# Layer 1 in four passes over the image, with one product for the rows of dt, B and C

### Which function is being tuned?

```python
xn = _ln(xh, norm_w, norm_b)
p = xn @ w_in.T
x1, x2 = (p[..., :C], p[..., C:])
u = x1 @ ssm_in_w.T
xss, z = (u[..., :C], u[..., C:])
z = silu(z); xss = silu(xss)
xd = einsum('bhwd,kcd->bhwkc', xss, x_proj_w)        # k = 4 groups
dtr, Bv, Cv = xd[..., :12], xd[..., 12:20], xd[..., 20:]
dt = softplus(einsum('bhwkr,kdr->bhwkd', dtr, dt_w) + dt_b)
bc = sum(Bv * Cv, axis=-1)
gain = sum(bc[..., None] * dt + Ds, axis=-2)         # over k
y = _ln(xss * gain, out_norm_w, out_norm_b) * z
s = y @ ssm_out_w.T
return x + transpose(s * silu(x2) @ w_out.T)
```

### What was edited?

Layer 1 becomes four passes over all 8 chunks of an image: the first norm (its result goes to `ys`), the three products with their silu (`xss`, `z` and `sx2` for the whole image stay in SBUF), the dt pass with the gain, and the second norm with the last two products. B, C and dt rows come from one product with 128 output rows, which one ScalarE instruction copies; the row of ones for the bias comes from that instruction's bias. Banks and buffers rotate by chunk. The sum that the next layer starts with (`scan_start`) moves from DVE at the end to ScalarE, chunk by chunk. The weights that only layer 1 needs are one tensor, loaded in the phase ahead, beside `l1_w`, which that phase holds already.

```diff
-def ln_root(act, S, r, banks, rstd, eps):
-
-    act.preload_act_table_set("natural_log_exp_and_others")
+def ln_root(act, S, r, banks, rstd, eps, load=True):
...
+    if load:
+        act.preload_act_table_set("natural_log_exp_and_others")
...
+                sp.dma_start(extra, t.inp["l1_extra"]).then_inc(G.next_weights, 16)
+                sp.wait_ge(G.next_weights, 16)
...
+    dtw = extra[0:K * DTR1 + 1, 0:K * C].rearrange("p (k c) -> p k c", k=K)
+    pick = extra[64:64 + K * DS1, 0:K * HC].rearrange("p (k c) -> p k c", k=K)
+    one_at = extra[:, K * C:K * C + 1]
+    ddp = extra[0:HC, K * C + 1:K * C + 1 + 2 * K]
...
+    xss, z, sx2 = (halves(cv.take(HC, 2 * L), L) for _ in range(3))
+    xc = take_pair(cv, 2, 3)
+    ez = xc
+    term = take_pair(cv, 2, 3)
+    sq, rstd = term[0:2], [term[2][:, m, :] for m in range(2)]
+    bc = [cv.take(128, T)[64:64 + K * DS1, :] for _ in range(2)]
...
+    conv_bank = lambda j: (6, 0, 2, 4)[j % 4]
+    dt_bank = lambda d: 2 * (d % 2)
+    spread_bank = lambda d: 4 + d % 2
+    rows_bank = lambda i: 6 + i % 2
+    CONVS = (wu[:, :, 0:C], wu[:, :, C:2 * C], wx2)
...
+                def mean1(i):
+                    if i >= 3:
+                        pe.wait_ge(A.ln_centered, i - 2)
+                    ln_mean(pe, A, bank(i % 3), w["mean"], chunk(xs, i))
+
+                mean1(0)
+                mean1(1)
                 for h in range(2):
...
+                    pe.wait_ge(A.ln_out, i + 1)
+                    for m in range(3):
+                        j = 3 * i + m
+                        if j == 1:
+                            pe.wait_ge(A.ln_centered, NCH)
+                            pe.wait_ge(A.ln_std, NCH)
+                        if j >= 4:
+                            pe.wait_ge(G.conv_done, j - 3)
+                        conv192(pe, ps, (conv_bank(j), conv_bank(j) + 1), CONVS[m], chunk(ys, i)).then_inc(G.conv_made, 1)
+
+                def project(i):
+                    if i >= 2:
+                        pe.wait_ge(G.rows_copied, i - 1)
+                        pe.wait_ge(G.bc_done, i - 1)
+                    for h in range(2):
+                        mm = pe.matmul(ps[:, rows_bank(i), :], xr[:, h, :], chunk(xss, i)[:, h, :], start=h == 0, stop=h == 1)
+                    mm.then_inc(G.rows_made, 1)
+
+                def dt_of(i, k):
+                    d = K * i + k
+                    if k == 0:
+                        pe.wait_ge(G.rows_copied, i + 1)
+                    if d >= 2:
+                        pe.wait_ge(G.dt_done, d - 1)
+                    for h in range(2):
+                        mm = pe.matmul(bank(dt_bank(d) + h), dtw[:, k, h * HC:(h + 1) * HC], rows[i % 2][0:K * DTR1 + 1, :],
+                                       start=True, stop=True)
+                    mm.then_inc(G.dt_z, 1)
+
+                def spread(i, k):
+                    d = K * i + k
+                    if k == 0:
+                        pe.wait_ge(G.bc_done, i + 1)
+                    if d >= 2:
+                        pe.wait_ge(G.term_done, 2 * (d - 1))
+                    pe.matmul(bank(spread_bank(d)), pick[:, k, :], bc[i % 2], start=True, stop=True).then_inc(G.bc_spread, 1)
+
+                pe.wait_ge(G.conv_done, 3 * NCH - 2)
+                project(0)
+                pe.wait_ge(G.conv_done, 3 * NCH)
+                for i in range(NCH):
+                    dt_of(i, 0)
+                    dt_of(i, 1)
+                    if i + 1 < NCH:
+                        project(i + 1)
+                    spread(i, 0)
+                    dt_of(i, 2)
+                    spread(i, 1)
+                    dt_of(i, 3)
+                    spread(i, 2)
+                    spread(i, 3)
+
+                def mean2(i):
+                    if i >= 2:
+                        pe.wait_ge(M.ln_centered, i - 1)
+                    pe.wait_ge(G.y_done, i + 1)
+                    ln_mean(pe, M, bank(6 + i % 2), w["mean"], chunk(ys, i))
+
+                def variance2(i):
+                    if i >= 2:
+                        pe.wait_ge(M.ln_std, i - 1)
+                    ln_variance(pe, M, i, bank(4 + i % 2), w["mean"], sq[i % 2])
+
+                def last_conv(i):
+                    pe.wait_ge(G.s_done, i + 1)
+                    pe.wait_ge(G.x_done, i)
+                    conv192(pe, ps, (2, 3), wo, chunk(sx2, i)).then_inc(G.o_made, 1)
+
+                pe.wait_ge(G.rows_copied, NCH)
+                pe.wait_ge(G.bc_done, NCH)
+                mean2(0)
+                mean2(1)
+                pe.wait_ge(G.term_done, 2 * K * NCH)
+                variance2(0)
+                for i in range(NCH):
+                    if i + 2 < NCH:
+                        mean2(i + 2)
+                    if i + 1 < NCH:
+                        variance2(i + 1)
+                    pe.wait_ge(G.yz_done, i + 1)
+                    pe.wait_ge(G.s_done, i)
+                    conv192(pe, ps, (0, 1), so, chunk(z, i)).then_inc(G.out_made, 1)
+                    if i:
+                        last_conv(i - 1)
+                last_conv(NCH - 1)
...
+                def square(S, i):
+                    if i >= 2:
+                        act.wait_ge(S.ln_var, i - 1)
+                    ln_square(act, S, i, xc[i % 3], sq[i % 2])
+
+                def root(S, i, at):
+                    if i >= 2:
+                        act.wait_ge(S.ln_normed, i - 1)
+                    ln_root(act, [S], i, [bank(at)], [rstd[i % 2]], t.eps, load=i == 0)
+
+                square(A, 0)
+                for i in range(NCH):
+                    if i + 1 < NCH:
+                        square(A, i + 1)
+                    root(A, i, 3 + i % 3)
+                    if i:
+                        ln_bias(act, A, i - 1, xc[(i - 1) % 3], w["b"], chunk(ys, i - 1))
+                    if i < 2:
+                        act.wait_ge(G.wu_made, i + 1)
+                        act.activation(wu[:, i, :], ps[0:HC, 6 + i, 0:2 * C], ACT.Copy).then_inc(G.wu_ready, 1)
+                ln_bias(act, A, NCH - 1, xc[(NCH - 1) % 3], w["b"], chunk(ys, NCH - 1))
+
+                for i in range(NCH):
+                    for m, out in enumerate((xss, z, sx2)):
+                        j = 3 * i + m
+                        act.wait_ge(G.conv_made, j + 1)
+                        act.activation(chunk(out, i), two(conv_bank(j)), ACT.Silu).then_inc(G.conv_done, 1)
+
+                def copy_rows(i):
+                    act.wait_ge(G.rows_made, i + 1)
+                    if i >= 2:
+                        act.wait_ge(G.dt_z, K * (i - 1))
+                        act.wait_ge(G.bc_done, i - 1)
+                    act.activation(rows[i % 2], ps[:, rows_bank(i), :], ACT.Identity, bias=one_at).then_inc(G.rows_copied, 1)
+
+                copy_rows(0)
+                for i in range(NCH):
                     for k in range(K):
+                        d = K * i + k
+                        act.wait_ge(G.dt_z, d + 1)
+                        if d >= 3:
+                            act.wait_ge(G.term_done, 2 * (d - 2))
+                        act.activation(ez[d % 3], two(dt_bank(d)), ACT.Softplus).then_inc(G.dt_done, 1)
+                        if k == 1 and i + 1 < NCH:
+                            copy_rows(i + 1)
+
+                def scan_start(i):
+                    act.wait_ge(G.x_done, i + 1)
+                    for h in range(2):
+                        act.activation(chunk(ys, i)[:, h, :], chunk(xs, i)[:, h, :], ACT.Identity, scale=dsum2[:, h:h + 1])\
+                           .then_inc(G.init_done, 1)
+
+                act.wait_ge(G.dsum2_done, 1)
+                act.wait_ge(G.gain_done, (K - 1) * NCH)
+                square(M, 0)
+                root(M, 0, 4)
+                square(M, 1)
+                ln_bias(act, M, 0, xc[0], w["ob"], xc[0])
+                for i in range(NCH):
+                    if i + 1 < NCH:
+                        root(M, i + 1, 4 + (i + 1) % 2)
+                    if i + 2 < NCH:
+                        square(M, i + 2)
+                    if i + 1 < NCH:
+                        ln_bias(act, M, i + 1, xc[(i + 1) % 3], w["ob"], xc[(i + 1) % 3])
+                    if i:
+                        scan_start(i - 1)
+                scan_start(NCH - 1)
...
+                def term_of(i, k):
+                    d, n = K * i + k, (K - 1) * i + k - 1
+                    out = term[n % 3] if k else chunk(ys, i)
+                    v.wait_ge(G.dt_done, d + 1)
+                    v.wait_ge(G.bc_spread, d + 1)
+                    if k and n >= 3:
+                        v.wait_ge(G.gain_done, n - 2)
+                    for h in range(2):
+                        v.tensor_tensor(out[:, h, :], ez[d % 3][:, h, :], bank(spread_bank(d)), ALU.mult)\
+                         .then_inc(G.term_done, 1)
+
+                def y_of(i):
+                    v.wait_ge(G.gain_done, (K - 1) * (i + 1))
+                    for h in range(2):
```

(219 more changed lines are left out.)

38 lines of the change are left out of this document (removed).

### Where does the old version spend its time?

The page is one execution under the profiler, slowest core; times in us unless marked ns, Lnnn a source line. Parts: engine busy times, 40 slices in busy tenths (PEclk is TensorE's granted clock), DMA queues, the critical chain, the costliest instruction groups (busy, mean ns, idle before and its releaser), DMA issues. The chain is left out here.

```text
span 31701.6 us, 155505 instructions
## 1 busy us (share of the span) xinstructions
PE 21864.5 (69%) x40992; PEld 5726.7 (18%) x40992; DVE 22793.5 (72%) x11912; ACT 14161.4 (45%) x17217; POOL 20794.0 (66%) x5013
## 2 busy tenths in 40 slices
PE   7777477774777747777477774777747777477774
PEld 1121111211112111121111211112111121111211
DVE  7848678486784857848578485784867848678486
ACT  5535255352553525535255352553525535255352
POOL 6839378393783937839378393783937839378393
PEclk8878688786887868878688886887868878688786
DMA  4525345253452534525345253452534525345253
GB/s 112 121 49 130 74 113 120 51 129 75 112 119 51 130 76 110 119 51 129 76 111 119 53 130 75 110 118 52 128 75 112 120 50 130 76 111 119 51 128 75
DMA packets 1063979, 3083.26 MB, mean 97 GB/s; under 512 B 326904, under 2 KB 345496, under 8 KB 1053872
## 3 DMA queue, kind: packets, MB, share of 16 engines
q1 hardware_dynamic: 1063088, 3073.31, 43.1%
HBM read 1280.32 MB, written 165.22 MB: 46 GB/s over the span
## 5 line engine op out<-in xcount | busy, mean ns | idle before, releaser
L723 DVE TENSOR_TENSOR_SCAN arena<-ps,arena 128x1024 f32<-128x1024 f32 x6144 | 13947.2, 2318 | 973.6 <-ACT ps L651 973.5
L760 POOL TENSOR_TENSOR arena<-arena 128x2048 f32<-128x2048 f32 x3072 | 13855.3, 4526 | 1042.1 <-ACT arena L660 1030.3
L565 PE MATMUL ps<-arena,scan_consts 128*32 128x512 f32 x24576 | 12001.3, 659 | 3337.5 <-POOL arena L760 3334.9
L651 ACT ACTIVATE ps<-arena 128x1024 f32<-128x1024 f32 x6144 | 6813.5, 1110 | 6779.5 <-DVE arena L723 6774.4
L706 DVE TENSOR_TENSOR arena<-ps,arena 128x2048 f32<-128x2048 f32 x2048 | 4692.6, 2291 | 1944.1 <-ACT ps L636 1939.6
L565 PEld LDWEIGHTS ps<-arena,scan_consts 128*32 128x32 f32 x24576 | 2648.5, 120 | 13000.2 <-issue 8091.1
L752 POOL TENSOR_TENSOR arena<-arena 128x2048 f32<-128x2048 f32 x1024 | 4636.1, 4527 | 315.8 <-DMA arena<-arena 254.1
L549 PE MATMUL ps<-xs,arena 96*128 96x512 f32 (+1 forms) x4096 | 2975.8, 880 | 899.0 <-DVE arena L706 866.7
L740 POOL TENSOR_TENSOR arena<-arena,xs 96x1024 f32<-96x1024 f32 x512 | 1339.0, 2616 | 2088.8 <-ACT arena L621 2088.8
L636 ACT ACTIVATE ps<-arena 128x1024 f32<-128x1024 f32 x2048 | 2075.8, 1014 | 1153.3 <-DMA arena<-arena 1152.7
L1027 POOL TENSOR_TENSOR arena<-arena 96x1024 f32<-96x1024 f32 x192 | 445.9, 2341 | 3089.5 <-DVE arena L1118 3089.5
(11 more groups left out here) (116 smaller groups left out, 12601.4 us busy)
## 6 DMA issues: line engine op xcount, KB each, us to landing
arena<-arena SPq DMA_DIRECT2D x3072, 512.0 KB, 7.4
arena<-rows_scratch SPq DMA_DIRECT2D x2048, 512.0 KB, 7.3
rows_scratch<-arena SPq DMA_DIRECT2D x256, 128.0 KB, 8.0
gate_scratch<-arena SPq DMA_DIRECT2D x64, 384.0 KB, 3.4
arena<-gate_scratch SPq DMA_DIRECT2D x64, 384.0 KB, 5.7
xs<-x_in SPq DMA_DIRECT2D x8, 3072.0 KB, 24.1
out<-arena SPq DMA_DIRECT2D x64, 384.0 KB, 3.0
fold_scratch<-arena SPq DMA_DIRECT2D x8, 2916.0 KB, 16.6
```

The source lines that it names most:

```text
L565: mm = pe.matmul(ps[32 * q:32 * q + 32, YBANK + half, :], state_sum, ring[:, P % RING, u, half * T:(half + 1) * T], start=False, stop=r == ...
L651: act.activation(decay_bank(U), dt_rep[:, dt_slot[g], :], ACT.Exp, scale=neg_a[:, col:col + 1])\
L723: v.tensor_tensor_scan(state, flip(decay_bank(U), k), state, 0.0 if first else carry[:, p, u:u + 1], ALU.mult, ALU.add).then_inc(S.h_made, 1)
L760: pool.tensor_tensor(ring[:, P % RING], ring[:, P % RING], c_rep[:, 2 * n:2 * n + 2, :], ALU.mult)\
```

### How fast was the old version?

| | before |
|---|---|
| measured time, median of 3 | 31683.03 us |
| the profiled execution's own time | 31703.38 us |
| its span in the trace | 31701.6 us |
| TensorE (PE) busy | 21864.5 us, 69% |
| VectorE (DVE) busy | 22793.5 us, 72% |
| ScalarE (ACT) busy | 14161.4 us, 45% |
| GpSimd (POOL) busy | 20794.0 us, 66% |
| mean granted TensorE clock, share of full speed | 0.811 |

### Did it help?

The kernel now needs 1.6% less time.

The changed kernel took 31170.36 us (median of four, 31150.74 to 31205.37) against 31688.76 us for the kernel before in the same comparison: a ratio of 0.9837, interval 0.9825 to 0.9849. That is 518 us less, 65 us per image. The span of the profiled execution fell from 31701.6 to 31155.4 us. In the traces layer 1 lasts, from the last addition of the phase ahead to the first transfer of the next phase, 493.2 us on average over the eight images before (491.5 to 495.8) and 426.9 after (426.6 to 427.2): 66 us less, so all of the gain lies in this layer.

A forecast was written before the change was run, and what follows sets the result against it. TensorE was taken to bound layer 1. Per image, 88 us away less 44 back, plus 18 added, gave 62 us, 500 over eight images: 31180 us, range 30700 to 31430.

The forecast's parts named there:

- The rows products: Six row products of a chunk become two: 64 records, 27 us per image away; 32 remaining at half clock, 14 us back.
- Waits around second norm and gate: Last pass: a neighbouring chunk's work fills TensorE's waits around second layer norm and gate, 48 us per image away.
- three joints between passes: Between layer 1's passes: the engines drain and fill again, estimated at 6 us each, 18 us per image back.
- The weights' load in the phase ahead: Before layer 1's first product: about 8 of 21.7 us for the weights' DMA are now hidden, per image.
- The end of the phase: End of layer 1: the closing scale of the image goes, about 5 us per image.
- Full-clock starts of the dt stage: Dt stage, now one stretch: three of four full-clock starts are lost, some 12 us per image back.
- 18 us more: Dt pass and norms: 96-partition records may lift the clock, pipelined norms end some half-clock stretches; 18 us per image gained.
- The half clock itself: Dt pass: expected at half clock throughout, since 24 of 28 records per chunk still have few partitions.
- if the dt pass held full clock: Alternative for the dt pass: its 224 records save another 96 us per image, kernel near 30400 us; no chance given.

### Why was the prediction right in its sum and wrong in one step?

The main cause: TensorE sets the time of layer 1, before and after, and the change took products and waits from it. In the traces, on average over the eight images, TensorE's waits inside the layer fell from 50.1 to 16.0 us, its busy time from 418.3 to 400.6, the time before its first product by 7.8 us and the end of the phase by 6.7, together 66 us. Two separate kernels show the two largest parts. With only the merged product for the rows of dt, B and C put into the kernel before, the time was 31459 us, 232 of the 518 us. With only the last pass of the changed kernel put back to two chunks at a time, it was 31485 us, 314 us of the gain lost. The predicted time was 31180 us, the measured 31170 us.

Point by point, per image, of about 65 us gained; the readings are those of one image, whose layer 1 became 68.8 us shorter (the trace has two records for each float32 product):

- **The rows products: 64 of 96 records go, 27 us, and the 32 that are left run at half clock, 14 back.** Right: 44.3 us became 26.5, 18 us less against the forecast 13. The merged product alone in the kernel before gave 29 us, since its records stayed at full clock there (8 in 3.6 us).
- **Waits around second norm and gate, 48 us away, and three joints between passes, 6 us each, back.** Right in direction, and close in sum: TensorE's waits went from about 50 us to 16, 34 net against 30. The parts were less exact. Of the 48 us, 4.2 were a wait at the first norm of the first pair. The waits at second norm and gate fell from 43.8 us to 6.2, by 38. The joints, forecast at 18, show as waits of 3.1, 0.9 and 3.7 us, 7.7 together, which the sums here contain. The first norm has most of what is left, 8.8 us: 3.1 before its last variance product, and 1.4 before those of four other chunks, for ScalarE's squares.
- **The weights' load in the phase ahead, 8 us.** Right: the kernel that loads them at the phase's start again took 63 us more, 7.8 per image.
- **The end of the phase, 5 us for the scaling of the image.** Undersized: from the end of the last addition to the image to the first transfer of the next phase it was 11.4 us and is 4.8. The 4.6 us scaling on DVE went, 1.3 us on ScalarE came, and what follows it shortened by 3.3 us (6.7 to 3.4), a term that the prediction did not have. The trace shows what it is: at the end of a phase GpSimd clears the phase's semaphores one after the other, and the new layer has 37 of them in place of 83, 2.9 us in place of 6.1. The row of these instructions before and after (count, ns of one, first and last start):

```profile
L79 POOLq EVENT_SEMAPHORE_RANGE_CLEAR  x83: 44/44/44, 2093.7 to 2099.8; - x83
L80 POOLq EVENT_SEMAPHORE_RANGE_CLEAR  x37: 44/44/44, 2025.2 to 2028.1; - x37
```

- **Full-clock starts of the dt stage, 12 us lost.** Close: the kernel before began the dt stage of each pair at full clock (below, eight dt products in 3.67 us and later eight in 7.14), the changed kernel begins it once per image. The dt and spread products rose from 153.3 to 169.7 us, 16 us. Some 6 of them are the finer order: at each change between products on 49, 32 and 96 partitions 0.25 us pass beyond the products' own time (a chunk takes 25.63 us, its 28 records at 0.853 us 23.9, with seven changes), and a chunk before had four of them; that leaves 10 for the lost starts.

```profile
1785.01 3.67 PE L986 MATMUL ps<-arena 49*96 49x512 f32 x8
1788.61 2.83 PE L994 MATMUL ps<-arena 32*96 32x512 f32 x4
1791.37 7.14 PE L986 MATMUL ps<-arena 49*96 49x512 f32 x8
```

- **18 us more, because the products on 96 partitions in the dt pass "may lift the clock now and then" and the pipelined norms "end some half-clock stretches".** The first half failed. Through 154 us of the dt pass the granted clock was 0.50, with TensorE busy all of them: four such records among 28 lift nothing. The second half held, but for the products beside the norms: `conv192` fell from 152.4 to 140.0 us and the weight product from 5.4 to 2.7, 15 us together, as few of them start at half clock behind a wait any more. The norms' own products gained nothing (70.2 and 70.6 us). Before, the first 4 us of `conv192` behind a gate look like this, and the 14 us after them; the changed kernel has 1.00 in the pass of the three products behind the first norm, and 0.96 in its last pass:

```profile
1850.00:1854.00 4.00, 3.19 (x4) 1.24 (x5) 4.00 (x6) 1.33 (x3) 0.00 (x0) 0.50 0.00 0
1854.00:1868.00 14.00, 14.00 (x29) 5.08 (x28) 4.30 (x4) 3.35 (x5) 0.00 (x0) 0.86 0.00 0
```

So the sum came out within 10 us in part by luck: the joints cost less than forecast, the finer order of the dt pass, which had no term, cost 6 us, and of the two reasons for the 18 us one gave nothing while the other nearly filled it.

The half clock itself was named rightly: padding the dt products to 128 partitions with zeros, as many products in the same order, brought the granted clock of the pass from 0.50 to 1.00 and the kernel to 30464 us; the prediction had put the kernel near 30400 us if the dt pass held full clock. The Trainium skill, page "TensorE: Matmul & The Clock Gate", Part 1, names two levels of clock and a gate that activity releases. The trace agrees on the levels (granted 0.50, 1.2 GHz, in the dt pass; 1.00, 2.4 GHz, in the pass of the three products). A pass that is busy in 154 of 154 us and stays at the lower one differs from the page's "busy/warm" row, and the measurement decides. The Trainium skill, same page, section "Why this matters for your kernels", says that a single product on 32 partitions takes as long as one on 128. At equal clock the trace agrees: 617 and 607 ns mean in the padded kernel.

The parts do not add up freely. In the kernel before, the merged product was worth 232 us; the changed kernel with the merged product made three times over, as many records as before, was only 63 us slower, since those extra 96-partition products brought the dt pass's clock from 0.50 to 0.63 in the windows read. This difference is about as large as the spread of the changed kernel's runs; that it is far from 440 us, the price of the extra records at half clock, is sure.

### What carries over to other kernels?

Where one engine sets the time, price a change by that engine's records and waits, stretch by stretch, and each at the clock that its own row shows. Short waits cost twice: in the last pass in pairs, a wait of 4 us also left part of the next products at half clock (eight in 5.37 us in place of 3.65). Look for a stretch in which TensorE never stops and still has a granted clock of 0.50: filling the operand's partitions, even with zeros, was worth more here (707 us) than the whole restructuring (518 us). And count a phase's semaphores: each cost 0.07 us when it was cleared at the end.

### What did the runs show of the hardware?

- Busy alone does not bring full clock. Products on 49 and 32 partitions, with a seventh on 96, ran at 0.50 for 154 us; on 128 and 32, with the same seventh on 96, at 1.00 for 90 us; on 49 and 32, with a third on 96 partitions, at 0.63.
- More products can cost nearly nothing: eight more records per chunk added 0.5 us (25.6 to 26.1), because they raised the clock of the others.
- A change of shape between products can cost TensorE time: in the dt pass about 0.25 us each at half clock and 0.15 at full on average (a chunk of the padded kernel takes 13.03 us, its 28 records 0.4275 each, with seven changes). It does not go by the partition count alone. In the kernel before, from 32 to 48 weight columns, both on 96 partitions, the next product starts 0.52 us after the last in place of 0.43; in the padded kernel the step from 128 to 96 partitions has no such gap (0.43). Between the norms' products, all of one shape, nothing is lost (4 records in 1.72 us).
- GpSimd clears semaphores one at a time, about 0.07 us apart: 83 took 6.1 us and 37 took 2.6 to 2.9, and the next phase's first transfer comes behind them.
